# Routing stage: one token tile in four normalised on GpSimd, the low part of the shared weights made there too, and VectorE's reads of finished logits moved back by one batch

### What is the reference?

```python
xn = layernorm(x)                                  # x: (16, 512, 128) float32
x = x + attention(layernorm(xn) * g + b)           # 16 heads of 16
      + ffn(xn)                                    # 2 shared experts, and 8 routed ones
...
logits = xf @ router_w.T + expert_bias             # xf: 8192 tokens x 128
rw, sel = top_k(logits, 2)                         # two experts per token
rw = softmax(rw)
out = sum over the two of rw * expert(xf) + shared experts (xf)
```

### What does the change do?

GpSimd takes the second tile of every batch, so VectorE normalises one tile, ScalarE two, GpSimd one. The subtraction that makes the low part of the shared weights, 128x1536, goes from VectorE's end of the stage to GpSimd, after the tiles of chunk 2. The 14 early scatters are cut into seven behind that subtraction, ahead of the tiles of chunk 3, and seven behind these. On VectorE the reading of old logits, and the picks of chunk 0, come one batch later. TensorE waits for three engines before a batch is turned.

```diff
-        normed = [sem("normed_dve"), sem("normed_act")]
+        normed = [sem("normed_dve"), sem("normed_act"), sem("normed_pool")]
...
         def _(pool):
...
-            picker["scatter"](pool, 0, EARLY)
+            def normalise(n):
+                pool.wait_ge(coef_step, (n // CHUNK + 1) * COEF)
+                t = n * NB + 1
+                pool.tensor_scalar(xn[:, t, :], xn[:, t, :], coef[:, 1, t:t + 1], coef[:, 2, t:t + 1],
+                                   ALU.mult, ALU.add).then_inc(normed[2], 1)
+            def split_shared():
+                pool.wait_ge(shared_hi_ready, 1)
+                pool.tensor_tensor(shared_w[:, 0, 1], shared_raw[:, :, :], shared_w[:, 0, 0].bitcast(F32), ALU.subtract)
+            for c in range(CHUNKS):
+                for j in range(CHUNK):
+                    normalise(c * CHUNK + j)
+                if c == CHUNKS - 2:
+                    split_shared()
+                    picker["scatter"](pool, 0, EARLY // 2)
+            picker["scatter"](pool, EARLY // 2, EARLY)
...
         # TensorE
-                for part in normed:
-                    pe.wait_ge(part, (n + 1) * NB // 2)
+                for part, tiles in zip(normed, (1, 2, 1)):
+                    pe.wait_ge(part, (n + 1) * tiles)
...
         # VectorE
-                for t in range(n * NB, n * NB + NB // 2):
-                    dve.tensor_scalar(xn[:, t, :], xn[:, t, :], coef[:, 1, t:t + 1], coef[:, 2, t:t + 1],
-                                      ALU.mult, ALU.add).then_inc(normed[0], 1)
+                t = n * NB
+                dve.tensor_scalar(xn[:, t, :], xn[:, t, :], coef[:, 1, t:t + 1], coef[:, 2, t:t + 1],
+                                  ALU.mult, ALU.add).then_inc(normed[0], 1)
...
-                    if j == 1 and c >= 2:
+                    if j == 2 and c >= 2:
                         read_logits(c - 2)
-                    if (c, j) == (2, 1):
+                    if (c, j) == (2, 2):
                         picker["begin_vector"](dve)
                         dve.wait_ge(consts, 1)
                         dve.wait_ge(logits_read, 1)
                         for part in range(PARTS - 1):
                             pick(dve, 0, part)
-                    if (c, j) == (2, 2):
+                    if (c, j) == (2, 3):
                         pick(dve, 0, PARTS - 1)
...
             second_variance()
-            split_shared()
             second_scale()
```

More of the change, by code:

```diff
@@ L958, in read_logits @@
                 dve.tensor_tensor(dst, src, bias, ALU.add).then_inc(logits_read, 1)
-            def split_shared():
-                dve.wait_ge(shared_hi_ready, 1)
-                dve.tensor_tensor(shared_w[:, 0, 1], shared_raw[:, :, :], shared_w[:, 0, 0].bitcast(F32), ALU.subtract)
             pick, PARTS = picker["pick"], picker["PARTS"]
```

### Where does the old version spend its time?

The page is one execution under the profiler, slowest core; times in us unless marked ns, Lnnn a source line. Parts: engine busy times, 40 slices in busy tenths (PEclk is TensorE's granted clock), DMA queues, the critical chain, the costliest instruction groups (busy, mean ns, idle before and its releaser), DMA issues.

```text
span 1097.1 us, 26346 instructions
## 1 busy us (share of the span) xinstructions
PE 1029.4 (94%) x8255; PEld 564.8 (51%) x8255; DVE 940.6 (86%) x1369; ACT 873.2 (80%) x1629; POOL 587.7 (54%) x624
## 2 busy tenths in 40 slices
PE   3489999997999999979999999999999999999998
PEld 2267777775778888723333333333333333333333
DVE  6868876565877888799999999999999999999992
ACT  4456666666777777639999999999999999999997
POOL 0557777704433334234647565765666475657446
PEclk9689999998999999959999999999999999999999
DMA  9124556555776666414444444444444444344421
GB/s 262 34 86 146 200 208 232 188 172 181 207 198 184 181 183 186 116 50 102 112 113 101 111 101 96 110 115 107 100 110 115 102 109 108 95 99 115 100 59 41
DMA packets 128281, 143.68 MB, mean 131 GB/s; under 512 B 17248, under 2 KB 82208, under 8 KB 128160
## 3 DMA queue, kind: packets, MB, share of 16 engines
q1 hardware_dynamic: 119968, 125.34, 43.4%
q0 software_dynamic: 8192, 16.79, 5.0%
HBM read 64.46 MB, written 43.55 MB: 98 GB/s over the span
## 4 chain that ended last, share of the span: by engine, by line
PE 54%; ACT 2%; DVE 1%; issue 0%; DVEq 0%
PE ps_out L558 26%; PE ps_t L540 23%; PE ps_s L530 2%; PE ps_t L521 2%; ACT oT L614 1%; DVE maxima L655 1%; ACT probs L632 0%; DVE attn L682 0%; DVE recip L678 0%; DVE total L317 0%; DVEq L219 0%; DVE shift L665 0%; DVEq L653 0%
## 5 line engine op out<-in xcount | busy, mean ns | idle before, releaser
L655 DVE TENSOR_REDUCE maxima<-ps_s 128x2 fp32r<-128x1024 f32 x512 | 587.4, 1214 | 12.3 <-PE ps_s L530 12.3
L632 ACT ACTIVATE probs<-ps_t 128x512 f32<-128x512 f32 x1024 | 538.5, 600 | 50.6 <-PE ps_t L540 31.7
L540 PE MATMUL ps_t<-q_stack,k_stack 32*128 32x512 f32 x1024 | 330.1, 497 | 0.5 <-ACT probs L632 0.5
L558 PE MATMUL ps_out<-probs,v_one 128*18 128x256 f32 x4096 | 321.7, 387 | 5.1 <-ACT oT L614 2.1
L540 PEld LDWEIGHTS ps_t<-q_stack,k_stack 32*128 32x128 f32 x1024 | 153.0, 182 | 227.6 <-ACT probs L632 129.3
L530 PE MATMUL ps_s<-k_stack,q_stack 32*128 32x512 f32 x1024 | 260.9, 506 | 7.6 <-DVE maxima L655 5.2
L1122 POOL DMA_INDIRECT slots_dram<-xn,slot_in x128 | 136.5, 1066 | 83.7 <-issue 40.9
L1613 POOL TENSOR_TENSOR t_w<-tile_w_raw,t_w 128x768 fp32r<-128x768 f32 x39 | 72.6, 1862 | 149.6 <-ACT t_w L1709 149.6
L429 POOL DMA_INDIRECT routed<-routed_dram,slot_tile x128 | 122.0, 953 | 36.6 <-issue 34.4
L558 PEld LDWEIGHTS ps_out<-probs,v_one 128*18 128x18 f32 x4096 | 69.2, 96 | 130.1 <-ACT probs L632 76.9
L473 POOL TENSOR_TENSOR attn<-turned,recip 128x256 f32<-128x256 f32 x31 | 19.9, 641 | 186.4 <-DVE recip L671 186.4
(11 more groups left out here) (173 smaller groups left out, 1492.5 us busy)
## 6 DMA issues: line engine op xcount, KB each, us to landing
k_stack<-k_terms SPq DMA_DIRECT2D x64, 256.0 KB, 3.8
q_stack<-q_terms SPq DMA_DIRECT2D x64, 256.0 KB, 4.5
tile_w_raw<-experts_dram SPq DMA_DIRECT2D x39, 384.0 KB, 3.3
tile_xt<-slots_dram SPq DMA_DIRECT2D x39, 256.0 KB, 3.8
routed_dram<-y_out SPq DMA_DIRECT2D x39, 256.0 KB, 3.4
xn<-x_dram SPq DMA_DIRECT2D x16, 256.0 KB, 5.3
scale_of<-scale_dram SPq DMA_DIRECT2D x16, 256.0 KB, 4.7
s_res<-x_dram SPq DMA_DIRECT2D x16, 256.0 KB, 3.1
```

What stands on the lines that cost most here:

```text
L540: pe.matmul(ps_t[:, at, :], k_stack[rows, g, m * P:(m + 1) * P], q_stack[rows, g, :], start=True, stop=True, tile_position=(j * ROWS, 0)). ...
L558: mm = pe.matmul(ps_out[j * ROWS:j * ROWS + 2 * PAIR_ROWS, cols], v_one[:, par, m, g * GROUP + j, c0:c0 + 2 * PAIR_ROWS], probs[:, m, j, c ...
L632: act.activation(probs[:, m, j, :], ps_t[:, at, :], ACT.Exp).then_inc(t_freed, 1)
L655: dve.tensor_reduce(maxima[:, par, j * NB + n:(j + 1) * NB + n + 1:NB], ps_s[:, at], AX_X, ALU.max).then_inc(s_freed, 1)
```

### How long did it take before?

| | |
|---|---|
| median of three executions | 1099.83 us (1099.49 to 1102.78) |
| profiled execution, its time | 1098.98 us |
| its span in the profile | 1097.1 us |
| busy over the span | TensorE 94%, VectorE 86%, ScalarE 80%, GpSimd 54% |
| busy in 27 to 55 us (28 us) | TensorE 12.21, VectorE 23.28, ScalarE 11.72, GpSimd 13.80 us |
| busy in 82 to 110 us (28 us) | TensorE 28.00, VectorE 24.02, ScalarE 19.10, GpSimd 21.28 us |
| granted TensorE clock in the same two | 0.62 and 1.00 |

### Faster or slower?

Run time stayed within half a per cent, up by 0.43%.

The changed kernel takes 1104.32 us (median; 1102.74 to 1106.46), the kernel before 1099.56 us in the same set (1097.93 to 1102.78): ratio 1.0043, 95% interval 1.0034 to 1.0052. It is slower by 4.8 us. The ratios in this document leave out one slow execution, of 4708.01 us, among the ten of the changed kernel with only the seven scatters ahead. Each trace shows one execution, and the executions of the kernel before differ by up to 4.9 us in this set, so that a difference of one or two us between a trace and a median says little.

The account below looks back on a forecast made before the run. Routing's block end, which all engines must reach, was taken to shift the whole kernel; GpSimd's chain from 37.7 to about 62.4 us closes it 2 to 3 us later, giving 1102.4 us, range 1099.4 to 1105.8.

Parts of the forecast that it names:

- VectorE's reordering: In routing, reading logits a batch later fills an idle wait; chunk 2's coefficients ready near 37.7 instead of 38.87 us.
- everything hangs on the start of the shared stage: At routing's block end: whatever shifts it from 60.34 us shifts the whole kernel by as much, and nothing else moves.
- The sum along GpSimd: In routing from 37.7 us: tiles 1.6, subtraction 3.7, scatters 8.9, tiles 1.6, scatters 8.9 us, ending about 62.4 us.
- The slow tile of 0.9 us: In routing, strongest way to clearly slower: two-pointer-scalar GpSimd tiles take 0.9 us, eight add 4 us; 1106.5 us; slower 0.38.
- the step from GpSimd's last scatter to the stage's end: At routing's end: GpSimd reaches the block's end at about 62.4 us after its scatters; no further time was counted.
- a start 2 to 3 us later: At routing's end: GpSimd now closes the stage, 2 to 3 us later than before, hiding the saved VectorE work.
- The logits' chain: In routing: TensorE turns chunk 3's first batch at 52.3 instead of 50.92 us; the chain ends some 1.5 us later.
- the likeliest case, within 0.3%: Whole kernel's time within 0.3% of the kernel before, chance 0.56; slower by over 0.3% had 0.38, faster 0.06.

### Why was the prediction right, and where it fell short?

The main cause of the 4.8 us is where the change puts GpSimd's early scatters. Seven stand ahead of its share of chunk 3 and hold that chunk up; seven stand at the end of routing, and the stage did not close until 2.18 us behind the last, which ended at 62.66 us. The shared stage's first matmul came at 64.84 us, 4.50 us later than before. With only the seven ahead kept it came at 62.36 us, with only seven behind at 61.17 us, with none at 58.59 us (that kernel then took 11.55 us more in the shared stage and was slower); with either seven alone the kernel's time was not clear of that before (ratios 1.0008 [0.9993, 1.0023] and 0.9999 [0.9986, 1.0011]). What was moved to GpSimd, a tile of each batch and the subtraction, is not it: made without early scatters, the change starts the shared stage 1.75 us earlier than the kernel before, and 1.28 us later than VectorE's reordering alone does (57.31 us).

- That everything hangs on the start of the shared stage: right. From its first matmul to the first expert matmul it took 198.07 us before and 198.32 us after, and to the end of the span 1036.8 and 1036.6 us.
- That VectorE's reordering brings chunk 2's coefficients to 37.7 us and chunk 3's to 47.6 us: right, 37.63 and 47.59 us. Done alone in the kernel before, the reordering gave 47.30 us, started the shared stage at 57.31 us, and the kernel took 1096.66 us, ratio 0.9948 [0.9932, 0.9965]. So taking VectorE's second tile away adds nothing. The later batches of a chunk hang on ScalarE's two tiles: in both kernels TensorE waits 0.64 us for them at the start of chunk 3's third batch.
- The sum along GpSimd: right. Four tiles of chunk 2 took 1.86 us (1.6 estimated), the subtraction 3.49 us (3.7), seven scatters from 43.17 to 52.09 us (8.9). It came to chunk 3 at 52.13 us (52) and ended its last scatter at 62.66 us (62.4). The slow tile of 0.9 us that was named as the strongest way to a larger loss did not come: one takes 0.466 us, 1.3 times VectorE's 0.353 us. The GPSIMD Engine Reference of the Trainium skill, section Engine selection, calls elementwise work with one input about line-rate on GpSimd and work with two inputs about twice as slow as on VectorE. The trace agrees on the second, 3.49 against VectorE's 1.70 us for the same subtraction, and has the one-input tile at the 1.3 times above.
- The term that was mis-sized: the step from GpSimd's last scatter to the stage's end was taken as nothing, so a start 2 to 3 us later was forecast. It is 2.18 us (62.66 to 64.84). The kernel before with 19 instead of 14 early scatters and nothing else shows it alone: its last scatter ends at 60.04 us, VectorE's last read at 59.82 us, and the next stage starts at 62.41 instead of 60.34 us. Where the last scatter was over 3 us old when VectorE finished, it cost nothing: in the kernel before, with only the seven ahead and with the reordering alone, the next stage began 0.32 to 0.33 us behind VectorE's last read. With this term the forecast sum would have given a start near 64.6 us.
- The logits' chain was put 1.5 us later; it was 2.66 us: 1.91 us from the turn of chunk 3 and 0.73 us from TensorE at a lower clock. After the change TensorE had been busy 0.45 of the 7.80 us before chunk 3's turns and was granted 0.50, the lower of its two levels (1.2 GHz), through to the end of routing; before the change it had been busy 1.45 of 4.90 us and was granted 0.63 on the mean. That the longer idling lowered the clock is not shown: with no early scatter TensorE had idled only 2.37 us before these turns and was granted 0.50 as well, with only the seven ahead it had idled 6.63 us and was granted 0.58. In the changed kernel this term is hidden: the chain by itself would have let the next stage begin near 63.0 us (62.68 and 0.32), and GpSimd closed the stage later than that.
- The time, 1104.32 us, lies inside the forecast range of 1099.4 to 1105.8 us, but the likeliest case, within 0.3%, was not the one that came: the loss is 0.43%. The forecast of 1102.4 us allowed 2.6 us for the later start; the 2.18 us left out make up the rest of the 4.8 us.

What stays open is what GpSimd does in those 2 us. The last scatter's data were moving until about 63.4 us in the changed kernel, and the next stage began 1.4 us later; with only seven behind it began 1.1 us after the data's end, in the kernel before with 19 scatters 1.6 us. No row names what was waited for, and no run has a block that ends without GpSimd.

### What carries over to other kernels?

Work that an engine shares with others in step must not stand behind a queue of work that nobody waits for: here seven scatters, 8.9 us, stood ahead of a 0.47 us tile that TensorE needed. At the end of a stage that all engines must reach, the engine that issues scatters should issue its last one early; here over 3 us early was enough. And a change of several parts is best priced part by part: the reordering alone was worth 3.0 us at the stage's end, and the other parts, the scatters' places above all, turned it into a loss.

### What did the runs show that was not expected?

- A scatter issued last before a stage's end held that end up until 1.89 us behind the scatter's recorded end (the change with only seven scatters, at the end), 2.18 us (the change) and 2.37 us (the kernel before with 19 scatters). Without a fresh one the next stage followed VectorE's last read by 0.32 to 0.33 us in four kernels: the one before, the change with only the seven ahead, the change with none, and the reordering alone.
- The shared stage holds 121 scatters without harm (with seven early ones the changed kernel took 197.66 us, with the seven ahead, and 198.15 us, with the seven behind, from the shared stage's first matmul to the first expert matmul) but not 128 (209.62 us): there VectorE waits 10.13 us, because a load that the stage needs stands in order behind loads that wait for all scatters.
